# Layer 2 attention: the outputs of two blocks of keys issued together, with four buffers of exponentials

## The diff under test

At every second block of keys (`kt` even) the "pv" steps of the two blocks before are issued, one behind the other, after the scores of that block; at odd `kt` none is issued. The exponentials rotate through four buffers, three in a tile of their own and one in `raw1`, and the exponential of a block waits for the outputs of the block four earlier.

```diff
--- before.py
+++ after.py
@@ -1516,8 +1516,9 @@
         mx = sb("l2_mx", [P, 2, HG * TPB], ctx=ctx)
         mxT = sb("l2_mxT", [HG * TPB, P], ctx=ctx)
         mp = sb("l2_mp", [HG * TPB, 2, 3, P], BF16, ctx=ctx)
-        pT2 = sb("l2_pT", [P, 2, HG, CH], ctx=ctx)
-        pT = [pT2[:, 0], pT2[:, 1], raw1[:].rearrange("p (g n) -> p g n", g=HG)]
+        pT3 = sb("l2_pT", [P, 3, HG, CH], ctx=ctx)
+        pT = [pT3[:, 0], pT3[:, 1], pT3[:, 2], raw1[:].rearrange("p (g n) -> p g n", g=HG)]
+        NPT = len(pT)
         oT = sb("l2_oT", [P, CH], ctx=ctx)
         rd = sb("l2_rd", [P, 2, TPC, HG], ctx=ctx)
         wog = w["w_l0_in"][:, 0:B * D].rearrange("p (b d) -> p b d", b=B)
@@ -1594,8 +1595,9 @@
                                 yield ("back", u - 1), s + done / out_cost
                             if h == 3 and (u, kt) in close_at:
                                 yield close_at[u, kt], s + done / out_cost
-                        if pending:
-                            yield pending.pop(), s + done / out_cost
+                        if kt % 2 == 0:
+                            while pending:
+                                yield pending.pop(0), s + done / out_cost
                         pending.append(("pv", s, qc, kt, width))
                 yield None, None
 
@@ -1625,7 +1627,7 @@
                 else:
                     yield step
                     at_out = at
-            yield pending.pop()
+            yield from pending
             yield ("copy", CPB * NSET - 1)
             yield ("back", CPB * NSET - 1)
             yield ("turn", NCH - 1)
@@ -1746,7 +1748,7 @@
                     for g in range(HG):
                         v0 = ((b * TPB + kt) * NH + h0 + g) * VR
                         tt = pe.matmul(ps[32 * g:32 * g + 32, 7, CH - width:CH], v[:, v0:v0 + 32],
-                                       pT[n_pv % 3][:, g, 0:width], start=kt == 0, stop=kt == (qc + 1) * TPC - 1,
+                                       pT[n_pv % NPT][:, g, 0:width], start=kt == 0, stop=kt == (qc + 1) * TPC - 1,
                                        skip_group_check=True)
                     tt.then_inc(pv_mm, 1)
                     n_pv += 1
@@ -1800,9 +1802,9 @@
                     _, s, qc, kt, h, q0, width = step
                     e = n_sc // HG
                     ac.wait_ge(sc_mm, n_sc + 1)
-                    if e >= 3:
-                        ac.wait_ge(pv_mm, e - 2)
-                    ac.activation(pT[e % 3][:, h, 0:width], ps[:, 4 + n_bank % 3, 0:width], ACT.Exp,
+                    if e >= NPT:
+                        ac.wait_ge(pv_mm, e - NPT + 1)
+                    ac.activation(pT[e % NPT][:, h, 0:width], ps[:, 4 + n_bank % 3, 0:width], ACT.Exp,
                                   scale=L2_SCALE).then_inc(exped, 1)
                     n_sc += 1
                     n_bank += 1
@@ -1945,7 +1947,7 @@
                 if step[0] == "score" and step[4] == HG - 1:
                     _, _, qc, kt, _, _, _ = step
                     if is_diagonal(qc, kt):
-                        block = pT[n_pv % 3][:, :, 0:P]
+                        block = pT[n_pv % NPT][:, :, 0:P]
                         gp.wait_ge(exped, HG * (n_pv + 1))
                         gp.affine_select(block, block, [[0, HG], [1, P]], ALU.is_ge, zero, base=0,
                                          channel_multiplier=-1).then_inc(masked, 1)
```

## The computation

```python
def _L2_attn_ref(x, w_qkv, w_out):
    qkv = x @ w_qkv
    q, k, v = jnp.split(qkv, 3, axis=-1)
    q, k, v = (to_heads(q), to_heads(k), to_heads(v))
    q = _apply_rope(q, cos, sin)
    k = _apply_rope(k, cos, sin)
    scores = jnp.einsum('bhqd,bhkd->bhqk', q, k) * scale
    scores = jnp.where(causal, scores, jnp.finfo(scores.dtype).min)
    attn = jax.nn.softmax(scores, axis=-1)
    out = jnp.einsum('bhqk,bhkd->bhqd', attn, v)
    return out.transpose(0, 2, 1, 3).reshape(B, S, D) @ w_out
```

## Where the time went without the edit

| what | value |
|---|---|
| median of three runs | 1269.99 us (1263.89 to 1276.1) |
| the profiled execution, its own time | 1272.3 us |
| its span | 1270.3 us |
| granted TensorE clock, mean over the span | 0.845 |
| TensorE matmul busy | 920.6 us (72%) |
| VectorE busy | 917.1 us (72%) |
| ScalarE busy | 570.9 us (45%) |
| GpSimd busy | 549.3 us (43%) |

### Profiler output for the unedited kernel

One profiled execution on the slowest core, in us unless ns is written; L12 is line 12 of the kernel. 1 busy time (PEld: TensorE's weight loads), 2 busy tenths in 40 slices (PEclk: granted clock), 3 DMA queues, 4 the chain that ended last, 5 costly groups with the idle time before them and its releaser, 6 DMA issues.

```text
span 1270.3 us, 18679 instructions
## 1 busy us (share of the span) xinstructions
PE 920.6 (72%) x5207; PEld 530.5 (42%) x5207; DVE 917.1 (72%) x1714; ACT 570.9 (45%) x1212; POOL 549.3 (43%) x553
## 2 busy tenths in 40 slices
PE   6957787878666685658888888867999292057992
PEld 3512232433334454312223322246999161056882
DVE  6588999999899837787877885066555569985333
ACT  3264566366132243505766667623554382032332
POOL 2036898699610132501111121124553478335753
PEclk9967899999877897858999999668999585567996
DMA  8000000000000020220111100042110200001113
GB/s 291 1 0 1 0 1 1 1 1 1 0 1 1 22 111 1 75 74 27 27 27 27 27 27 2 1 191 69 41 41 27 69 1 1 0 34 35 48 41 112
DMA packets 28017, 46.31 MB, mean 36 GB/s; under 512 B 8720, under 2 KB 16408, under 8 KB 26896
## 3 DMA queue, kind: packets, MB, share of 16 engines
q1 hardware_dynamic: 22672, 34.67, 8.6%
q0 software_dynamic: 4096, 8.35, 2.2%
q10 hardware_dynamic: 1152, 2.10, 0.4%
HBM read 34.46 MB, written 12.58 MB: 37 GB/s over the span
## 4 chain that ended last, share of the span: by engine, by line
PE 43%; DVE 31%; issue 10%; ACT 7%; POOL 5%; DMA 3%; SPq 1%; DVEq 0%; ACTq 0%; POOLq 0%
PE ps L2723 9%; PE ps L1748 6%; PE ps L2732 5%; PE ps L1733 5%; POOL sb_gs L889 4%; DVE sb_hs L750 3%; DVE sb_l_mxp L1862 2%; PE ps L1680 2%; DVE sb_stats L145 2%; DVE sb_xn L168 2%; PE ps L1688 1%; PE ps L588 1%; ACT sb_l_rc L2153 1%; ACT sb_l_pT L1805 1%; PE ps L471 1%
## 5 line engine op out<-in xcount | busy, mean ns | idle before, releaser
L1862 DVE TENSOR_REDUCE sb_l_mxp<-ps 128x2 f32<-128x1024 f32 (+3 forms) x152 | 171.4, 1164 | 44.0 <-PE ps L1680 42.7
L889 POOL TENSOR_TENSOR sb_gs<-sb_hs,sb_xp 128x512 f32<-128x512 f32 x128 | 161.4, 1280 | 30.6 <-DVE sb_hs L750 26.7
L1805 ACT ACTIVATE sb_l_pT<-ps 128x512 f32<-128x512 f32 (+3 forms) x256 | 111.3, 510 | 84.2 <-PE ps L1733 83.3
L588 PE MATMUL ps<-sb_gs,sb_ident 128*128 128x512 f32 x256 | 135.8, 613 | 1.0 <-POOL sb_gs L889 0.8
L2723 PE MATMUL ps<-sb_hT,sb_f_shared 128*128 x936 | 124.2, 284 | 6.4 <-issue 2.3
L2723 PEld LDWEIGHTS ps<-sb_hT,sb_f_shared 128*128 128x128 f32 x936 | 113.8, 196 | 14.8 <-issue 14.8
L1733 PE MATMUL ps<-sb_l_qk 51*128 51x512 bf16 (+3 forms) x384 | 94.5, 344 | 23.5 <-ACT sb_l_pT L1805 11.6
L849 ACT ACTIVATE sb_xp<-ps 128x512 f32<-128x512 f32 x96 | 57.2, 596 | 87.5 <-POOL sb_gs L889 61.1
L2793 DVE SCALAR_TENSOR_TENSOR sb_f_rows<-ps,sb_f_mask,sb_f_rows 128x128 f32 x78 | 27.4, 351 | 90.9 <-PE ps L2732 61.5
L2821 POOL DMA_INDIRECT moe_y<-sb_f_rows,sb_f_rowi x64 | 64.4, 1006 | 60.9 <-DVE sb_f_rows L2793 48.3
L2762 ACT ACTIVATE sb_f_hid<-ps 128x512 f32<-128x512 f32 x78 | 46.6, 597 | 90.8 <-PE ps L2723 89.2
(11 more groups left out here) (396 smaller groups left out, 2073.1 us busy)
## 6 DMA issues: line engine op xcount, KB each, us to landing
sb_sw_f_in<-w_f_in SPq DMA_DIRECT2D x2, 2048.0 KB, 10.5
sb_sw_f_out<-w_f_out SPq DMA_DIRECT2D x2, 2048.0 KB, 12.5
sb_l_qk<-spill SPq DMA_DIRECT2D x112, 32.0 KB
spill<-sb_l_parts SPq DMA_DIRECT2D x12, 256.0 KB, 3.5
moe_y<-c_f_zero SPq DMA_DIRECT2D x1, 2048.0 KB, 9.6
sb_sw_f_up<-w_f_up SPq DMA_DIRECT2D x1, 2048.0 KB, 13.4
moe_h<-sb_f_rows SPq DMA_DIRECT2D x8, 256.0 KB, 5.0
sb_f_rows<-moe_y SPq DMA_DIRECT2D x8, 256.0 KB, 6.1
```

The source lines that it names most:

```text
L588: pe.matmul(ps[:, 4 + e * CPB + hf, :], ident[:], gs[:, p % SL, :], start=False, stop=n == DS - 1).then_inc(acc, 1)
L889: gp.tensor_tensor(gs[:, q % SL, :], hs[:, q % SL, :], cs[:, k % 2, hf * CH:(hf + 1) * CH], ALU.mult).then_inc(times_c, 1)
L1805: ac.activation(pT[e % 3][:, h, 0:width], ps[:, 4 + n_bank % 3, 0:width], ACT.Exp, scale=L2_SCALE).then_inc(exped, 1)
L1862: dv.tensor_reduce(dst, src, AX_X, ALU.max).then_inc(max_out, 1)
```

## Forecast, written ahead of the run

No engine was full and TensorE set the pace with stalls; 0.3 us a pair over 48 pairs made some 13 us, less a third left 9 us, so 1261 us, range 1243 to 1278.

## Timing with the edit

The kernel now needs 1.8% more time.

The changed kernel takes 1293.29 us, the kernel before 1270.16 us (medians of ten runs each). The ratio is 1.0178, with a 95% interval of 1.0148 to 1.0208: the change costs 23 us. The profiled execution spans 1290.7 us against 1270.3 us.

A forecast was written before the change was run, and what follows sets the result against it.

The forecast's parts named there:

- durations at full clock would hold: Attention outputs: two blocks' outputs were taken as about 1.8 us on average, 2.1 us when 512 wide, from the kernel before.
- ScalarE's idle time would fall from 1.64 to 1.35 us a pair: Attention, per pair of key blocks: ScalarE dry once, 0.9 us with refill, other gaps 0.45 us; 0.3 us saved.
- the 9 us: Whole kernel: gain left from some 13 us over 48 pairs after discounting a third for TensorE being near its limit.
- outputs back to back save a few hundredths of a microsecond: Attention outputs on TensorE: making two blocks' outputs one behind the other may save a further few hundredths of a us.
- the strongest loss would be ScalarE starved by two outputs, at 1282 us: Attention: two 512-wide outputs, 2.1 us, starve ScalarE, 0.25 us more a pair; no own chance, slower by over 1% 0.14.
- the fourth buffer only allows the order: Exponential buffers in attention: the fourth only keeps ScalarE from waiting for the later outputs; no size given.
- the last block of all ended about 0.4 us later: End of attention: the last block of all was to end about 0.4 us later with the change.

## Looking back

### Why the prediction was wrong

**The main cause: the granted clock of TensorE.** The kernel took 1293.3 us instead of 1270.2 us. Making the outputs (the products of exponentials and values) of two 512-wide blocks of keys together, a wide pair, leaves stretches of 4.9 and 5.9 us in which TensorE makes scores, at the pace of ScalarE's exponentials, maxima and small transpositions, but no outputs. Toward the end of such a stretch the granted clock fell to 0.50 for some 3.4 us, about twice in each set of four heads, so the two outputs ran wholly or in part at 1.2 GHz: 2.96 and 3.60 us for the two wide pairs of a set, where each took 1.92 to 1.93 us at 2.4 GHz. A set became 34.0 us long instead of 30.6 us (the outputs of its first 512-wide block in the second chunk start at 623.59 and 654.15 us before). Two kinds of run show the cause from both sides. With the changed order kept and TensorE's waits filled with repeated matmuls, the clock stayed at 1.00 from 600 to 800 us and the kernel took 1277.3 us instead of 1293.3 us, while the same repeated matmuls in the kernel before cost 11.6 us. With only the two wide pairs of a set taken apart, and no work added, it took 1270.7 us, as before (1269.8 us); with only these two pairs together it took 1287.1 us.

The Trainium skill, "TensorE: Matmul & The Clock Gate", Part 1, says that "the default state is throttled, and activity releases the throttle", with 1.2 and 2.4 GHz as the two states. The trace agrees on the two states: the short stretches of the changed kernel had a granted clock of 0.50 or of 1.00, as from 657.3 to 660.6 us and from 660.7 to 667.4 us.

**That durations at full clock would hold.** The sum took two outputs as about 1.8 us on average and 2.1 us when 512 wide, from rows in which the granted clock was 1.00, and did not ask what the new order does to it. This is the step that failed. Stretches without outputs were 3.0 us long in most sets before, 3.6 us at the most; the real change was that the longest of a set became 5.9 us and more.

**That ScalarE's idle time would fall from 1.64 to 1.35 us a pair.** It rose to 2.18 us. Most of the rise is the clock's, but the forecast gain would not have come without it. The sum let ScalarE run dry once a pair, for 0.9 us, with at most three exponentials queued, 1.5 us, when the outputs begin. With the clock kept at 1.00 by filled waits it was dry for 1.44 us at the first wide pair of a set: when those outputs began at 660.55 us, 0.84 us of exponentials was left. At the second, ScalarE had been through for 1.1 us when the outputs began at 668.41 us, and it was idle for 3.29 us. In the changed kernel the two gaps were 2.84 and 5.34 us. Over 620 to 760 us with filled waits ScalarE was idle 1.72 us a pair in the grouped order (44.7 us over 26 pairs) and 1.81 us in the old one (45.6 us over 25.25 pairs). One long gap a pair is worth nearly what two short ones were: of the 0.3 us a pair, from which the 9 us were made, about a third shows near full clock, from one profile of each kernel.

**That outputs back to back save a few hundredths of a microsecond.** The direction was right and the size too small: at full clock the next matmul starts 1.86 us after two 512-wide ones begin, against 1.00 us after each one apart, so 0.14 us is saved. (The recorded durations, 1.92 us against 2 x 1.07 us, overlap what follows and say 0.22 us.) The Trainium skill, "TensorEngine Tiling (Array Packing)", Key Properties, says that changing the tiling mode drains TensorE; fewer changes between the full-width scores and the 32-column outputs would save such drains. The 0.14 us agree in sign, but no run separates a drain from the outputs' own start and end. Near full clock the grouping is worth nothing that the runs can tell from noise: with the same fillers in both, the grouped kernel took 1277.3 us (ratio 1.0020 to 1.0064) and the ungrouped one 1281.8 us (1.0049 to 1.0135).

**That the strongest loss would be ScalarE starved by two outputs, at 1282 us.** The side was right and ScalarE did wait longer, but not because two outputs in a row starve it. The four pairs a set with at most one 512-wide block can stay together at no measurable cost (ratio 1.0010, 0.9982 to 1.0039), and with filled waits and the clock at 1.00 the wide ones show no cost either: a set took 31.3 us with all pairs together and 31.4 us with none.

**That the fourth buffer only allows the order.** Right: with four buffers and the old order the kernel took 1271.7 us, ratio 0.9996.

**What stays open.** The two wide pairs alone bring 17 of the 23 us. The other four pairs cost nothing without them and some 6 us beside them, though the intervals of the two kernels (1.0105 to 1.0160 and 1.0148 to 1.0208) overlap. From 800 to 840 us the granted clock was 0.71 in the changed kernel and 0.91 with the wide pairs alone, but 0.68 in the kernel before; whether cold stretches toward the end of the stage are the reason was not tested. Whether the last block of all ended about 0.4 us later, as forecast, was not isolated either.

### What to carry to other kernels

When an order of work is changed so that TensorE's heavy matmuls come in larger portions, read the granted clock in the stretches between the portions and ask how much longer they get; a sum of durations taken at full clock holds only if that clock does. A test that costs little is to repeat matmuls inside waits: if more work makes the kernel faster, and the same work makes the kernel without the change slower, the clock was the limit. Grouping can be kept where the stretches stay short and given up where they don't, which here meant two pairs of six; the four that stayed gained nothing measurable.

### What was not expected of the hardware

A high busy share by the records did not keep the clock up. In the changed kernel TensorE shows 5.25 of 6.70 us busy at full clock (78%) right before a fall, with a longest wait of 1.41 us; in the kernel before, 2.09 of 3.00 us (70%) between two outputs led to none:

```profile
658.30:661.30 3.00, 2.09 (x23) 0.82 (x19) 2.47 (x5) 2.07 (x4) 0.47 (x1) 1.00 0.00 0
```

The clock can also fall without wide pairs. The kernel with four buffers in the old order, whose median equals that of the kernel before, had a granted clock of 0.66 from 640 to 650 us in its profiled execution, and that execution spanned 1275.7 us, 5.4 us more than the profiled one of the kernel before:

```profile
640.00:650.00 10.00, 9.69 (x64) 3.30 (x64) 6.67 (x8) 6.09 (x16) 1.91 (x3) 0.66 0.35 79
```

The cold stretch of the kernel with the wide pairs apart, at 610 to 622 us, looks alike. In both TensorE's matmuls had waited for a transfer right before the fall, 1.16 us until 639.97 us and 1.35 us until 610.10 us, and in the kernel before no matmul waited for one between 600 and 820 us and no weight load for longer than 0.8 us; no run tests whether that wait is the reason. Both kernels have one more fall, at 706 and 703 us, without such a wait. Falls like these may be behind part of the spread of the times before: of 25 executions the shortest, 1266.42 us, had a mean granted clock of 0.853 and the longest, 1282.91 us, one of 0.839.
